# A Mamba-style scan stage: x projections two groups ahead, taps spread over the scans, tile centring at the end of a round

**Profile.** One profiled execution on the slowest core, in us unless ns is written; L12 is line 12 of the kernel. 1 busy time (PEld: TensorE's weight loads), 2 busy tenths in 40 slices (PEclk: granted clock), 3 DMA queues, 4 the chain that ended last, 5 costly groups with the idle time before them and its releaser, 6 DMA issues. The chain is left out here.

```text
span 1658.3 us, 17027 instructions
## 1 busy us (share of the span) xinstructions
PE 1240.3 (75%) x5376; PEld 712.5 (43%) x5376; DVE 1137.8 (69%) x1821; ACT 916.6 (55%) x1477; POOL 839.9 (51%) x670
## 2 busy tenths in 40 slices
PE   5698989898989898856567766555410899999953
PEld 2233434343434343325344444354310677777642
DVE  5789898889898989959579888677520343343323
ACT  3896969596969695427767787543210333322310
POOL 6545445353536151035334444307776488788881
PEclk8899999999999999976579899755555899999985
DMA  6000000000000000038000000001111555555437
GB/s 236 1 0 0 1 0 0 1 0 0 1 0 0 0 0 1 0 136 291 0 1 2 0 0 0 1 1 53 54 53 50 108 81 85 90 78 79 58 34 209
DMA packets 80429, 70.69 MB, mean 43 GB/s; under 512 B 7760, under 2 KB 70640, under 8 KB 79984
## 3 DMA queue, kind: packets, MB, share of 16 engines
q1 hardware_dynamic: 50928, 46.61, 8.9%
q0 software_dynamic: 27136, 19.15, 8.5%
q10 hardware_dynamic: 2304, 4.20, 0.7%
HBM read 28.97 MB, written 40.96 MB: 42 GB/s over the span
## 5 line engine op out<-in xcount | busy, mean ns | idle before, releaser
L722 DVE TENSOR_TENSOR_SCAN g<-a,w 128x1024 f32<-128x1024 f32 x256 | 563.4, 2265 | 50.6 <-PE yp L344 43.1
L344 PE MATMUL yp<-g,diag_cb 128*128 128x512 f32 x1024 | 495.9, 631 | 65.4 <-DVE yg L673 37.1
L344 PEld LDWEIGHTS yp<-g,diag_cb 128*128 128x128 f32 x1024 | 198.2, 200 | 352.2 <-issue 243.3
L472 ACT ACTIVATE a<-dt,A 128x1024 f32<-128x1024 f32 x256 | 287.6, 1144 | 109.3 <-DVE g L722 106.3
L1500 POOL DMA_INDIRECT sums<-eyo,etoken x160 | 249.2, 1558 | 46.1 <-issue 42.4
L1447 ACT ACTIVATE ehid<-e_pH 128x512 f32<-128x512 f32 x160 | 95.6, 597 | 210.2 <-PE e_pH L1429 210.2
L1463 DVE TENSOR_SCALAR eyo<-e_pY,eweight 128x128 f32<-128x128 f32 x160 | 45.0, 344 | 186.1 <-DMA sums<-eyo,etoken 132.1
L1312 POOL DMA_INDIRECT slots<-orows,oidx x128 | 123.1, 962 | 90.8 <-DVE oidx L1273 52.1
L1436 PEld LDWEIGHTS e_pY<-w,ehid 128*128 128x128 f32 x1280 | 149.1, 192 | 19.2 <-issue 18.7
L1429 PE MATMUL e_pH<-exT,w 128*128 128x512 f32 x320 | 146.1, 599 | 5.8 <-DVE exT L1455 5.7
L1436 PE MATMUL e_pY<-w,ehid 128*128 128x128 f32 x1280 | 149.5, 275 | 0.4 <-DVE eyo L1463 0.4
(11 more groups left out here) (205 smaller groups left out, 1985.3 us busy)
## 6 DMA issues: line engine op xcount, KB each, us to landing
slots<-blank SPq DMA_DIRECT2D x20, 528.0 KB, 6.2
exr<-slots SPq DMA_DIRECT2D x40, 264.0 KB, 3.0
sums<-blank SPq DMA_DIRECT2D x13, 512.0 KB, 6.4
w<-in_w SPq DMA_DIRECT2D x16, 256.0 KB, 3.6
bufH<-sums SPq DMA_DIRECT2D x8, 512.0 KB, 7.2
out<-cfo ACTq DMA_DIRECT2D x16, 256.0 KB, 4.2
bufH<-in_x SPq DMA_DIRECT2D x1, 3072.0 KB, 15.8
bufX<-in_xT SPq DMA_DIRECT2D x1, 3072.0 KB, 22.7
```

What stands on the lines that cost most here:

```text
L344: i = nc.tensor.matmul(yp[:, q * CH:(q + 1) * CH], E.diag_cb[:, h, n, :], g_[j % G_RING][:, q * CH:(q + 1) * CH], start=(n == 0), stop=(n ...
L472: nc.scalar.activation(a[j_ring(g, j)][:], dt[g % 2][:, h, :], ACT.Exp, scale=E.A[:, h, n:n + 1]).then_inc(decay_ready, 1)
L722: nc.vector.tensor_tensor_scan(g_[j % G_RING][:], a[j_ring(g, j)][:], w[:, h, :], 0.0, ALU.mult, ALU.add).then_inc(scanned, 1)
```

**Starting point.**

| what | value |
|---|---|
| median of 3 runs | 1659.24 us (1658.37 to 1663.49) |
| the profiled execution's own time | 1660.09 us |
| its span in the profile | 1658.3 us |
| mean granted TensorE clock, whole span | 0.848 |
| scan stage, busy in the stretch 223.50 to 308.50 us (85.0 us, one group) | TensorE 77.18, VectorE 74.94, ScalarE 65.70, GpSimd 40.51 us |
| granted TensorE clock in that stretch | 0.94 |
| one scan (L722) / gate (L673) / drive (L684) on VectorE | 2.265 / 1.210 / 1.217 us |
| one decay (L472) / tap (L423) on ScalarE | 1.144 / 1.145 us |
| one drain of x (L402), z (L409), half of dt (L433, L434) | 1.114, 1.111, 1.101 and 1.104 us |
| exp (L438) and ln (L442) of softplus | 1.905 and 1.991 us |
| one table load of ScalarE, two of them with the silus | 1.283 us |
| one tap addition on GpSimd (L570) | 2.360 us |

**Computes.**

```python
h = _layernorm(x) * (1 + ca) + sa
xz = h @ Wi.T + bi
x_in, z = xz[..., :256], xz[..., 256:]
xc = causal_depthwise_conv(x_in, conv_w, taps=4) + conv_b
u = silu(xc)
dt = softplus(x_in[..., :32] @ Wdt.T + bdt)
A = -exp(A_log)
for t in tokens:                      # for every channel and each of the 16 states
    s = s * exp(dt * A) + dt * Bm * u
    y = sum_over_states(s * Cm)
x = x + ga * ((y * silu(z)) @ Wo.T + bo + h * Dv.mean())
...                                   # norm, attention, routing and experts follow
```

**Change tried.** The units of x are made two groups ahead instead of one, at positions 20 and 24 behind `h`; the units of `dt`, `z` and `h`, the taps, exp, ln and the normalisation's root get new positions; group 1's x units are made before the loop. GpSimd centres the tokens at the end of a round, one round earlier in the program, and adds the taps before it adds the skip.

```diff
-    PE_AT = {"out": 3, "x0": 5, "x1": 7, "dt0": 10, "dt1": 12, "z0": 15, "z1": 18, "h": 21}
+    PE_AT = {"out": 3, "dt0": 7, "dt1": 10, "z0": 13, "z1": 16, "h": 18, "x0": 20, "x1": 24}
     FRONT = ("h", "x0", "x1", "dt0", "dt1", "z0", "z1")
-    AHEAD = {"out": -1, "h": 2}
+    AHEAD = {"out": -1, "h": 2, "x0": 2, "x1": 2}
     LAG = A_RING + 1
-    TAP_AT = {13: (0, 0), 14: (0, 1), 15: (0, 2), 16: (0, 3), 18: (1, 0), 19: (1, 1), 20: (1, 2), 21: (1, 3)}
-    EXP_AT, LN_AT, SILU_AT = PE_AT["dt1"] + LAG + 1, PE_AT["z1"] + LAG, PE_AT["z1"] + LAG + 1
-    ROOT_AT = 12
+    TAP_AT = {7: (0, 0), 8: (0, 1), 12: (0, 2), 13: (0, 3), 15: (1, 0), 16: (1, 1), 18: (1, 2), 19: (1, 3)}
+    EXP_AT, LN_AT, SILU_AT = 19, 21, PE_AT["z1"] + LAG + 1
+    ROOT_AT = 3
...
-            front("h", 1)
+            for k in ("h", "x0", "x1"):
+                front(k, 1)
...
             drain_h(1)
+            drain_x(0, 1)
+            drain_x(1, 1)
...
                 if g == 2:
                     pool.wait_ge(x_late, 16)
+                else:
+                    pool.wait_ge(x1_ready, 2 * g - 5)
...
             set_first(0, 0)
+            centre(2)
             for g in range(NG):
                 set_first(g, 1)
-                if g + 2 < NG:
-                    centre(g + 2)
                 if g > 0:
                     add_mix(g - 1)
                 if g + 2 < NG:
                     normalise(g + 2)
+                if g + 1 < NG:
+                    add_taps(g + 1)
+                    add_soft(g + 1)
                 pool.wait_ge(drained, unit["h", g] + 1)
                 add_skip(g)
                 if g + 1 < NG:
-                    add_taps(g + 1)
-                    add_soft(g + 1)
                     set_first(g + 1, 0)
+                if g + 3 < NG:
+                    centre(g + 3)
             add_mix(NG - 1)
```

More of the change, by code:

```diff
@@ L218, in scan_phase @@
     unit, n_units = {}, 0
-    for k, g in [(k, 0) for k in FRONT] + [("h", 1)]:
+    for k, g in [(k, 0) for k in FRONT] + [("h", 1), ("x0", 1), ("x1", 1)]:
         unit[k, g] = n_units
```

**Outcome.** New time over old: 1.0062, so slower.

The changed kernel takes 1670.78 us (median of 6 runs, 1665.97 to 1674.51) against 1659.53 us of the kernel before (6 runs). The ratio is 1.0062, 95% interval 1.0043 to 1.0081: about 11 us slower. The profiled execution took 1674.51 us, the slowest of the six, with a span of 1672.7 us and a mean granted clock of 0.843; so its pieces add up to some 3 us more than the median.

A forecast was written before the change was run, and what follows sets the result against it. VectorE was taken to set the scan stage's time, idling for TensorE's state sums. Six groups at +3 us (18), the opening +6 and group 6 saving 6 gave +18 us: 1676 us predicted, range 1645 to 1696.

The forecast's parts named there:

- The first half gets about 7 us shorter: Scan stage, group's first half: with x0 and x1 gone, the middle gate comes about 7 us earlier, near 263 us.
- x0 waits for the drain of h, behind the silus, and TensorE falls to half clock: Group's positions 18 to 25: h drained near 282.6 us, TensorE idles 6 us, then may run at half clock.
- Scan 24 starts 2 to 5 us later, so a group costs 3 us more: Scan 24 moves from 284.5 to 286 to 289 us; six groups at +3 us make 18.
- the sum of ScalarE's work from the decay of position 12 to the drain of h: ScalarE busy without pause from about 238.4 us: 42 us by mean durations plus 2 waiting for a tap.
- Two more products ahead of the first decay cost 6 us: Opening of the scan stage: two more products and drains ahead of the first decay add 6 us.
- Group 6 saves 6 us: Group 6 of the scan stage has no h or x to make and saves 6 us.
- The forecast of +18: Whole kernel: six groups +18 us, opening +6, group 6 saves 6, together +18 us.
- its largest term: Six groups of the scan stage at +3 us each, 18 us.
- The way to the other side: ScalarE reaches the h drain 6 us earlier, a group takes about 82 instead of 85 us; kernel near 1639 us.

**Why the prediction was right on the whole and wrong in its parts.**

The forecast was 1676 us, in a range of 1645 to 1696, slower more likely than not; measured were 1670.78 and, in a second set of runs, 1672.29 us, 0.6 and 0.8% slower. The range and the side held.

**The main cause.** In each of the six groups that make the next x products, TensorE holds x0 until ScalarE has drained `h`, and that drain stands behind 6.4 us of silus and table loads. VectorE pays for it ahead of scan 24, 8.03, 7.86, 7.93, 8.81, 7.84 and 7.92 us in the six groups, 48 us together, and that eats the whole gain of the first half, 7.75 us in group 2. The loss that is left is mainly an opening that got 8 us longer. Moving the silus behind that drain, and nothing else, took the kernel from 1670.78 to 1633.48 us, 1.6% under the kernel before.

**The first half gets about 7 us shorter: right in size.** From the drive (the product that the scans of a half read) to the middle gate group 2 took 46.72 us before and 38.97 after, 7.75 us less; over groups 1 to 5 the mean gain is 7.2 us. The prediction laid all of it to the two units that left that half. With only GpSimd's centring and the root moved, the mean gain was already 3.5 us, with an output drain that no longer waits for GpSimd; the other 3.7 came with the moved units and taps, by subtraction and not by a run of their own. The prediction's sum put the centring at nothing. Alone it took the kernel to 1645.13 us, 0.9% under the kernel before, which is over half of the 1.6% that the kernel gains with the silus moved.

**x0 waits for the drain of h, behind the silus, and TensorE falls to half clock: right.** In group 2 TensorE stood 5.91 us (6 were forecast), and the four matmuls of x0 took 3.78 us instead of 1.88. The Trainium skill, "TensorE: Matmul & The Clock Gate", section "What's actually happening", says that the throttled clock is the default and that activity releases it; the traces agree for x0, with 1.88 us for the same four matmuls in the kernel with the silus moved, where they followed other work without a pause.

**Scan 24 starts 2 to 5 us later, so a group costs 3 us more: mis-sized.** From the drive, scan 24 starts after 61.2 us, against 60.9 before: 0.3 us later in that group. Groups 0 to 5 together became 7 us longer, not 18. The step that failed is the sum of ScalarE's work from the decay of position 12 to the drain of h. It was added up from mean durations, 42 us and 2 of waiting, from 238.4 us on; that put the drain's end 59 us after the drive, and it came at 55.3. About 1.3 us of the 3.8 is an earlier start of the stretch. The rest is a stretch of 41.7 us, with 2.5 of waiting in it, instead of 44: ScalarE's instructions overlap, and decays, taps and drains of 1.10 to 1.15 us start about 1.0 us apart. The Trainium skill, "ScalarE: Activation LUTs", section "What ACT_TABLE_LOAD costs", says that back-to-back ACTIVATEs overlap by about 93 ns; the trace comes near it, with 0.11 us for a decay that starts 1.04 us after a tap of 1.15 us.

**Two more products ahead of the first decay cost 6 us: mis-sized.** From the first drive to the first scan the changed kernel took 14.34 and 14.35 us in its two traces, the kernel before 6.18: 8.2 us. x0 must wait for the drain of h here as well, and its product runs at half clock (3.78 us), which puts its drain 3.87 us behind that of h; x1 adds 2.07 us, and the two drains 2. In the first trace the first scan started 12.0 us later than before, but 3.7 of that lie ahead of the drive, with products of the opening at half clock (x1 of group 0 took 3.71 us and z1 3.78), which in the second trace of the same kernel took 1.98 us each, as in the trace of before. With x1's product and the two drains put into group 0 the 8.2 us were gone, and group 0 took 2.6 us longer (3.0 with the silus moved too); between whole kernels that gave 1.5 to 5.6 us, within overlapping intervals.

**Group 6 saves 6 us: a little less.** It has no h, x0 or x1 to make, and took 77.2 us instead of 82.0, 4.8 less.

The terms as measured, from the second trace: +8.3 for the opening, +6.9 for groups 0 to 5, -4.8 for group 6, which is the 10.4 us by which the stage's last gate comes later. The forecast of +18 was about 8 too high: its six groups were 11 us too dear, its opening 2 too cheap, and its saving in group 6 1 too large. That 1676 lay so close is in part luck, since its largest term was more than twice too large and the misses partly cancelled. (Added up, 1659 and 18 make 1677.)

**The way to the other side** named in the prediction was that ScalarE reaches the drain of h 6 us earlier and a group falls to 82 us, 1639 us in all. With the silus moved behind the drain that came about, and more: in group 2 the drain of h ended 47.0 us after the drive, 12 earlier than summed, groups 0 to 6 took 75.5 to 78.7 us, and the kernel 1633 us.

**What to carry to other kernels.**

When a unit of work moves, look at what it must wait for on its new place: two products that share a PSUM tile are tied to the drain between them, and on an engine that works in order that drain stands behind whatever is written before it. Put long blocks that no engine awaits at once, such as functions with their table loads, behind a short drain that another engine awaits; here one position was worth 37 us. And the pause of TensorE was paid twice here, as 5.9 us of wait and as 1.9 us more for x0 behind it.

**What the runs showed of the hardware.**

A sum of ScalarE's mean durations overstates a busy stretch: instructions of 1.10 to 1.15 us follow each other at about 1.0 us, which made about 3 us in the stretch of 42 us above.

The same opening does not always run at the same clock. In two traces of the very same kernel the product of z1 took 3.78 and 1.98 us, that of x1 3.71 and 1.98, and the first scan started at 64.84 and 61.15 us; of a difference of a few us between two single traces, such a share belongs to neither kernel.

Not every pause of TensorE was followed by half clock. Behind the pause of 5.9 us x0 took 3.78 us in all six groups of the changed kernel. Behind the pause of 3.2 to 3.3 us between two groups, with the silus moved, the same twelve matmuls took 5.42 us in group 2, 7.11 in group 3 and 8.43 in group 4. So the granted clock of groups 1 to 5 was 0.93 to 0.95 in the changed kernel and 0.96 to 1.00 with the silus moved; in the group at 1.00 VectorE, busy for 74.43 of 75.52 us, was the bound.
